# Four graph layers on eight cores: the last three items in an order of their own, and the scale chain of layers 4 and 5 on two engines

## The chip, the cores and the metric

The kernel runs on all eight cores of one Trainium2 chip, each core with an eighth of the graphs and a copy of the weights; the cores do not exchange anything. The metric is the device time in microseconds of the slowest core.

## What is computed

An input of 128 graphs with 64 nodes and 384 features goes through four residual graph layers, each followed by a layer norm. The first and the fourth have two passes inside, so that there are six passes, numbered 0 to 5. The change touches the fourth layer (passes 4 and 5):

```python
for l in range(L):                      # L = 2: passes 4 and 5
    m_left = h @ W_left[l].T
    m_right = h @ W_right[l].T
    u = (h @ m_left.T) / temper * upper_triangle_of_adj_with_diagonal + (h @ m_right.T) / temper * transposed_upper_triangle
    delta = exp(u) * adj
    attention = delta / (sum(delta, axis=2) + 1e-10)
    ctx = attention @ (h @ W_lin[l].T + b_lin[l])
    h = relu((ctx - mean(ctx)) / (std(ctx, ddof=1) + 0.001) * ln_a[l] + ln_b[l])
x = layernorm(x + h)
```

The kernel does not divide `ctx` by the sum of `delta`. It normalises the undivided context with a scale of 1 / (std + 0.001 * denom), which is the same.

## The kernel before

Two graphs lie side by side on 128 partitions and are one item. A core has 8 items (`PAIRS`), and each pass runs over them; two passes are one stage with 16 items (`RUN`). Items are numbered through the stage and the passes, so that the last stage has items 32 to 47 and `LAST` is 47. Items 32 to 39 are pass 4, items 40 to 47 pass 5. A stage's code is a pipeline written out by hand: in step s every engine does one part of several items, and `item(k)` is the item that entered k steps ago. Each engine has a function `body(s, item)`, and the order of the calls in it is the order on the engine. Engines wait for one another through semaphores, one per result (`Count`).

In the last stage one item goes through these parts. TensorE turns the input (`transpose_x`), and every second step it makes a `feature_major` product for two items, once with the left matrix (m = 0) and in the next step with the right one (m = 1): 27 matmuls, since every product is done in three parts (`three`). ScalarE keeps the result (`m_kept`). `product` gives u for both triangles; VectorE's `take_logits` applies the masks that GpSimd made (`umask`), ScalarE takes the exponential, and VectorE's `mask` multiplies by the edges and sums up. TensorE turns the result (`transpose_delta`), ScalarE copies it (`take_delta_t`). `value` is the product with W_lin in nine matmuls; ScalarE copies it out of PSUM, GpSimd adds the bias (`add_bias`), and TensorE's `context` multiplies both. VectorE takes statistics of the context and centres it (`take_context`: `ctx_statistics`, `ctx_aggregate`, `centre`), `guard` adds 1e-10 to the sum, GpSimd's `ctx_scale` makes the scale in four one-column operations, and VectorE applies it (`scale_and_offset`). In pass 5 VectorE then adds the input (`residual`), takes statistics (`z_statistics`, `z_aggregate`), GpSimd makes the outer layer norm's scale and shift in three one-column operations (`z_scale`), ScalarE applies them (`finish`), and SyncE stores the result.

The lags set what meets in a step: in step s TensorE's `product`, `transpose_delta` and `context` are those of item(4), `value` that of item(3), GpSimd's `ctx_scale` that of item(5), and `scale_and_offset`, `residual` and `finish` those of item(6). The products of all items of the stage go through one PSUM bank (47's has its own), the contexts through another (`CTX_BANK`, bank 1), the values through a third (`LIN_BANK`, bank 6). `context` of an item therefore waits until VectorE has centred the one before. For items 46 and 47 the bodies have exceptions (`n == LAST`, `item(3) == LAST`): the product of 47 comes right behind that of 46, and GpSimd scales these two a step early. Steps are s = 0 to 21; the last one in which TensorE, ScalarE, VectorE and GpSimd have work for the items below 45 in the usual order is s = 16.

## Time and profile before

| | |
|---|---|
| time, median of 3 runs | 400.23 us (397.35 to 400.45) |
| the profiled execution | 397.95 us |
| its span on the slowest core | 396.2 us (cores 393.0 to 396.2) |
| TensorE matmuls busy | 358.4 us (90%) |
| VectorE, ScalarE, GpSimd busy | 267.8, 209.1, 214.3 us |

The span is from the first to the last instruction of a core; the time is some 1.75 us longer. In the rows below PE is TensorE, DVE VectorE, ACT ScalarE and POOL GpSimd. A line such as L1104 is that of the kernel before; where a helper makes the operation, all its uses have one line.

### The profile page before, as it was taken

The numbers are of one execution on the slowest core, as the hardware profiler recorded it, in microseconds if no ns is written. First come the engines' busy times: TensorE is split into PE (matmuls) and PEld (weight loads), VectorE is DVE, ScalarE is ACT, GpSimd is POOL, SyncE is SP. The second block draws the span as 40 slices with busy tenths as digits, with TensorE's granted clock in tenths as the row PEclk, the third lists the DMA queues.
The fourth block names the chain that finished last, engine by engine and source line by source line (L and its number), as shares of the span: only waits on it lengthen the run. The fifth ranks groups of instructions, "written<-read, shape, count | busy, mean of one in ns | idle before, by whom it ended". The sixth has DMA issues, their size and how long they took to land.

```text
span 396.2 us, 9351 instructions; the slowest of 8 cores (393.0 to 396.2 us)
## 1 busy us (share of the span) xinstructions
PE 358.4 (90%) x3206; PEld 319.6 (81%) x3206; DVE 267.8 (68%) x738; ACT 209.1 (53%) x450; POOL 214.3 (54%) x413
## 2 busy tenths in 40 slices
PE   7589999998989998999999999888999999999960
PEld 4477888887778988899999999777889889898930
DVE  3418887788798888877776777456446574656684
ACT  4625665655645374554547565654474545444322
POOL 7054454626646543444445567557646464667775
PEclk9989999999999999999999999999999999999985
DMA  8942602320300222113131311333022000001102
GB/s 197 223 151 65 108 4 65 124 67 6 105 6 3 66 49 84 26 45 86 26 85 25 85 26 25 93 97 95 2 74 67 17 8 13 8 14 48 36 21 79
DMA packets 21119, 24.04 MB, mean 61 GB/s; under 512 B 11344, under 2 KB 18000, under 8 KB 21072
## 3 DMA queue, kind: packets, MB, share of 16 engines
q1 hardware_dynamic: 21072, 23.44, 22.2%
q8 instruction: 26, 0.43, 0.5%
q14 instruction: 21, 0.17, 0.2%
HBM read 18.62 MB, written 1.57 MB: 51 GB/s over the span
## 4 chain that ended last, share of the span: by engine, by line
PE 68%; issue 7%; ACT 7%; POOL 6%; DVE 6%; DMA 3%; SPq 1%; POOLq 0%; DVEq 0%; ACTq 0%
PE bank L474 47%; PE bank L744 3%; DMA w_raw<-in_weights 3%; PE bank L675 3%; PE bank L658 3%; PE bank L508 3%; PE bank L546 3%; PE bank L542 2%; PE bank L630 2%; ACT w_hi L809 2%; POOL attn_work L1508 1%; POOL zln L1465 1%; ACT hidden_or_k L935 1%; ACT attn_work L850 1%; PE bank L558 1%
## 5 line engine op out<-in xcount | busy, mean ns | idle before, releaser
L474 PE MATMUL bank<-w_hi,xt_hi 128*128 128x384 f32 x240 | 87.4, 364 | 6.0 <-ACT attn_work L850 2.6
L474 PE MATMUL bank<-xt_hi,w_hi 128*128 128x256 f32 x288 | 82.9, 288 | 0.0
L474 PE MATMUL bank<-w_hi,xt_lo 128*128 128x384 f32 x240 | 81.1, 338 | 0.0
L474 PE MATMUL bank<-w_lo,xt_hi 128*128 128x384 f32 x240 | 81.1, 338 | 0.0
L474 PE MATMUL bank<-xt_lo,w_hi 128*128 128x256 f32 x288 | 79.8, 277 | 0.0
L474 PE MATMUL bank<-xt_hi,w_lo 128*128 128x256 f32 x288 | 79.8, 277 | 0.0
L1021 DVE TENSOR_TENSOR xt_lo<-bank,xt_hi 128x384 fp32r<-128x384 f32 x48 | 26.5, 552 | 54.1 <-ACT whole_inputs L797 37.6
L474 PEld LDWEIGHTS bank<-xt_hi,w_hi 128*128 128x128 f32 x288 | 54.1, 188 | 3.2 <-issue 3.1
L474 PEld LDWEIGHTS bank<-xt_lo,w_hi 128*128 128x128 f32 x288 | 54.2, 188 | 0.0
L474 PEld LDWEIGHTS bank<-xt_hi,w_lo 128*128 128x128 f32 x288 | 54.1, 188 | 0.0
L474 PEld LDWEIGHTS bank<-w_hi,xt_hi 128*128 128x128 f32 x240 | 45.5, 190 | 10.0 <-DVE xt_lo L1021 3.0
L474 PEld LDWEIGHTS bank<-w_lo,xt_hi 128*128 128x128 f32 x240 | 45.7, 191 | 0.0
L474 PEld LDWEIGHTS bank<-w_hi,xt_lo 128*128 128x128 f32 x240 | 45.5, 190 | 0.0
L1462 POOL TENSOR_SCALAR zln<-zmv 128x1 f32<-128x1 f32 x32 | 7.7, 242 | 65.1 <-DVE zmv L1124 64.6
L1029 DVE TENSOR_TENSOR w_lo<-w_raw,w_hi 128x384 fp32r<-128x384 f32 x48 | 31.0, 678 | 12.0 <-ACT w_hi L809 12.0
L850 ACT ACTIVATE attn_work<-bank 64x384 f32<-64x384 f32 x64 | 31.1, 485 | 14.7 <-PE bank L474 14.0
L1560 POOL TENSOR_TENSOR attn_work<-attn_work,top 128x384 f32<-128x384 f32 x32 | 26.6, 832 | 21.5 <-DVE top L1269 19.7
L1508 POOL TENSOR_TENSOR attn_work<-attn_work,vec 128x384 f32<-128x384 f32 x32 | 32.7, 1046 | 4.4 <-ACT attn_work L850 4.3
L908 ACT ACTIVATE attn_work<-attn_work 128x384 f32<-128x384 f32 x32 | 16.5, 523 | 32.6 <-POOL attn_work L1560 32.6
L822 ACT ACTIVATE normed<-z,zln 128x384 f32<-128x384 f32 x31 | 22.0, 711 | 21.2 <-POOL zln L1468 21.1
L1594 POOL TENSOR_TENSOR graph_work<-graph_work,vec 128x384 f32<-128x384 f32 x16 | 16.0, 1001 | 31.0 <-ACT graph_work L997 31.0
L792 ACT ACTIVATE xt_hi<-bank 128x384 fp32r<-128x384 f32 x48 | 23.4, 490 | 15.9 <-PE bank L508 15.3
(137 smaller groups left out, 767.1 us busy)
## 6 DMA issues: line engine op xcount, KB each, us to landing
w_raw<-in_weights SPq DMA_DIRECT2D x18, 576.0 KB, 4.4
v_in<-v_kept_tile SPq DMA_DIRECT2D x64, 49.5 KB, 2.0
vec<-in_vectors SPq DMA_DIRECT2D x6, 288.0 KB, 5.1
normed<-in_x SPq DMA_DIRECT2D x8, 192.0 KB, 10.9
edges<-in_adj SPq DMA_DIRECT2D x48, 32.0 KB, 1.7
out<-normed SPq DMA_DIRECT2D x8, 192.0 KB, 1.9
vec<-in_vectors SPq DMA_DIRECT2D x2, 480.0 KB, 7.1
vec<-in_vectors SPq DMA_DIRECT2D x4, 192.0 KB, 6.6
```

What stands on the lines that cost most here:

```text
L474: last = nc.tensor.matmul(outp, l(c), r(c), start=(c == 0 and k == 0), stop=(c == C - 1 and k == 2))
L508: last = nc.tensor.transpose(turned(n)[:, c * P:(c + 1) * P], source(n)[:, c * P:(c + 1) * P], ident[:, :])
L546: last = nc.tensor.matmul(bank[:, CTX_BANK[2], 0:D], delta_t[:, b], lin_values[:, b], start=True, stop=True)
L792: nc.scalar.activation(xt_hi[:, n % 4].rearrange("p c i -> p (c i)"), turned(n), ACT.Copy).then_inc(xt_hi_ready.sem, 1)
L822: nc.scalar.activation(target(n), z_of(n), ACT.Identity, bias=zln[:, n % 2, 2:3], scale=zln[:, n % 2, 1:2]).then_inc(fin_ready.sem, 1)
L850: last = nc.scalar.activation(values[to, n % 2, g * D:(g + 1) * D], bank[halves[g], m, 0:D], ACT.Copy)
L908: nc.scalar.activation(probs[:, 2 * first:2 * end], shifted[:, 2 * first:2 * end], ACT.Exp, scale=SCALE[n // PAIRS]).then_inc(probs_ready[ ...
L1021: nc.vector.tensor_tensor(xt_lo[:, n % 4].rearrange("p c i -> p (c i)"), turned(n), xt_hi[:, n % 4].rearrange("p c i -> p (c i)").bitcast( ...
L1029: nc.vector.tensor_tensor(w_lo[:, w, c], w_raw[:, m % RAW, c], w_hi[:, w, c].bitcast(fp32), ALU.subtract).then_inc(weights_lo, 1)
L1508: nc.gpsimd.tensor_tensor(both, both, vec[:, n // PAIRS % 2, g], ALU.add).then_inc(sides_kept[g].sem, 1)
L1560: nc.gpsimd.tensor_tensor(shifted[:, slots], scores[:, slots], top[:, n % 2, slots].unsqueeze(2).broadcast_to([P, count, N]), ALU.subtract ...
L1594: nc.gpsimd.tensor_tensor(lin_values[:, n % 2], lin_values[:, n % 2], vec[:, n // PAIRS % 2, 0], ALU.add).then_inc(lin_kept.sem, 1)
```

## The change

Two things change. First, in passes 4 and 5 GpSimd's `ctx_scale` makes only the square root of the variance; VectorE makes the rest in a new function, `scale_of`, ahead of every `scale_and_offset`: a `tensor_scalar` (root times a constant, plus `denom`, which `guard` now multiplies by 0.001 at once) and a `reciprocal`. This holds for all 16 items of the last stage. Second, steps 17 and 18 are written out for items 45 to 47 in a function `end(s)` on each engine, and steps 19 to 21 have no work left but the stores. Item 47 has banks of its own for its value and its context, VectorE adds the bias of items 46 and 47 straight out of PSUM (`keep_lin`), and item 47's `finish` is done by VectorE (`finish_last`). The `body` functions lose their exceptions for the last items. The core of the diff:

```diff
+        LAST_CTX_BANK, LAST_LIN_BANK = 7, 3
...
-        ln_step = [Count(f"ln_step{k}", REL if k == 2 else GRAPH) for k in range(3)]
+        ln_step = [Count(f"ln_step{k}", DIGCN) for k in range(2)]
+        ln_root = Count("ln_root", REL)
+        ln_sum = Count("ln_sum", REL)
...
-                    sp.wait_ge(*fin_ready.upto(n))
+                    sp.wait_ge(*((last_ready, 1) if n == LAST else fin_ready.upto(n)))
...
                 pe.wait_ge(*delta_parts_ready.upto(n))
-                if centred.has(n - 1):
+                if n == LAST:
+                    pe.wait_ge(*xt_lo_ready.upto(n))
+                elif centred.has(n - 1):
                     pe.wait_ge(*centred.upto(n - 1))
...
+                def end(s):
+
+                    if s == RUN + 1:
+                        product(LAST - 2)
+                        features(LAST - 1, 1, range(C - 1))
+                        transpose_delta(LAST - 2)
+                        features(LAST - 1, 1, (C - 1,))
+                        context(LAST - 2)
+                    elif s == RUN + 2:
+                        product(LAST - 1)
+                        value(LAST - 1, 0, lin_bank(LAST - 1))
+                        transpose_delta(LAST - 1)
+                        product(LAST)
+                        context(LAST - 1)
+                        value(LAST, 0, lin_bank(LAST))
+                        transpose_delta(LAST)
+                        context(LAST)
...
+                    if s == RUN + 1:
+                        exponentials(LAST - 2)
+                        take_delta_t(LAST - 2)
+                        keep_features(LAST - 1, 1)
+                        finish(LAST - 4)
+                        finish(LAST - 3)
+                    elif s == RUN + 2:
+                        exponentials(LAST - 1)
+                        take_delta_t(LAST - 1)
+                        exponentials(LAST)
+                        take_delta_t(LAST)
+                        finish(LAST - 2)
+                        finish(LAST - 1)
...
-                    nc.vector.tensor_scalar(denom[:, b], dsum[:, b], 1e-10, None, ALU.add
+                    nc.vector.tensor_scalar(denom[:, b], dsum[:, b], 1e-10, 1e-3, ALU.add, ALU.mult
...
+            def scale_of(n):
+
+
+                b = n % 2
+                dve.wait_ge(*ln_root.upto(n))
+                dve.wait_ge(*denom_ready.upto(n))
+                nc.vector.tensor_scalar(ln[:, b, 2:3], ln[:, b, 1:2], (float(D) / (D - 1)) ** 0.5, denom[:, b],
+                                        ALU.mult, ALU.add).then_inc(ln_sum.sem, 1)
+                dve.wait_ge(*ln_sum.upto(n))
+                if offset.has(n - 2):
+                    dve.wait_ge(*offset.upto(n - 2))
+                nc.vector.reciprocal(ln[:, b, 6:7], ln[:, b, 2:3]).then_inc(ln_scale.sem, 1)
+
             def scale_and_offset(n):
+                if n // PAIRS in REL:
+                    scale_of(n)
...
+            def finish_last(n):
+                dve.wait_ge(*zln_scale.upto(n))
+                dve.wait_ge(*z_mean.upto(n))
+                nc.vector.tensor_scalar(target(n), z_of(n), zmv[:, n % 2, 0:1], zln[:, n % 2, 1:2],
+                                        ALU.subtract, ALU.mult).then_inc(last_ready, 1)
...
+                def keep_lin(n):
+
+                    dve.wait_ge(*value_ready[0].upto(n))
+                    dve.wait_ge(*ctx_ready.upto(n - 2))
+                    nc.vector.tensor_tensor(lin_values[:, n % 2], bank[:, lin_bank(n), 0:D], layer_vector(n, 0), ALU.add
+                                            ).then_inc(lin_kept.sem, 1)
+
+                def normalise(n):
+                    scale_and_offset(n)
+                    residual(n)
+                    z_statistics(n)
+                    z_aggregate(n)
+
+                def end(s):
+
+                    if s == RUN + 1:
+                        take_logits(LAST - 2)
+                        mask(LAST - 2)
+                        scale_and_offset(LAST - 4)
+                        guard(LAST - 2)
+                        residual(LAST - 4)
+                        z_statistics(LAST - 4)
+                        z_aggregate(LAST - 4)
+                        normalise(LAST - 3)
+                        take_context(LAST - 2)
+                    elif s == RUN + 2:
+                        take_logits(LAST - 1)
+                        mask(LAST - 1)
+                        guard(LAST - 1)
+                        normalise(LAST - 2)
+                        keep_lin(LAST - 1)
+                        take_logits(LAST)
+                        mask(LAST)
+                        take_context(LAST - 1)
+                        guard(LAST)
+                        keep_lin(LAST)
+                        normalise(LAST - 1)
+                        take_context(LAST)
+                        normalise(LAST)
+                        finish_last(LAST)
...
-                    nc.gpsimd.tensor_scalar(at[0], var, float(D) / (D - 1), None, ALU.mult
-                                            ).then_inc(ln_step[0].sem, 1)
-                    pool.wait_ge(*ln_step[0].upto(n))
-                    nc.gpsimd.tensor_tensor(at[1], at[0], plus_half[:, :], ALU.pow).then_inc(ln_step[1].sem, 1)
-                    pool.wait_ge(*ln_step[1].upto(n))
-                    pool.wait_ge(*denom_ready.upto(n))
-                    nc.gpsimd.tensor_scalar(at[2], denom[:, b], 1e-3, at[1], ALU.mult, ALU.add
-                                            ).then_inc(ln_step[2].sem, 1)
-                    pool.wait_ge(*ln_step[2].upto(n))
-                    nc.gpsimd.tensor_tensor(at[6], at[2], minus_one[:, :], ALU.pow).then_inc(ln_scale.sem, 1)
+                    nc.gpsimd.tensor_tensor(at[1], var, plus_half[:, :], ALU.pow).then_inc(ln_root.sem, 1)
...
+                    if s == RUN + 1:
+                        make_masks(LAST - 1)
+                        ctx_scale(LAST - 3)
+                        z_scale(LAST - 4)
+                        z_scale(LAST - 3)
+                        ctx_scale(LAST - 2)
+                    elif s == RUN + 2:
+                        make_masks(LAST)
+                        z_scale(LAST - 2)
+                        for n in (LAST - 1, LAST):
+                            ctx_scale(n)
+                            z_scale(n)
```

On VectorE, in the step that holds items 46 and 47 (the sum of item 46's masked exponentials is the first row, `dsum`; `denom` is `guard`, `y_b` `scale_and_offset`, `z` `residual`). Before:

```order
L1052 ISA dsum 128x1
L1349 TENSOR_TENSOR graph_work<-bank,graph_work 128x128
L1355 TENSOR_TENSOR graph_work<-graph_work 128x64
L1104 SCALAR_TENSOR_TENSOR y_b<-y,ln,vec 128x384
L1051 TENSOR_TENSOR graph_work<-graph_work,edges 128x64
L1052 ISA graph_work,dsum<-graph_work,edges 128x64
L1052 ISA dsum 128x1
L1067 TENSOR_SCALAR denom<-dsum 128x1
L1113 SCALAR_TENSOR_TENSOR z<-y_b,normed 128x384
L1084 BN_STATS stats<-bank 128x6
```

And in the changed kernel:

```order
L1107 ISA dsum 128x1
L1122 TENSOR_SCALAR denom<-dsum 128x1
L1160 TENSOR_SCALAR ln<-ln,denom 128x1
L1165 RECIPROCAL ln<-ln 128x1
L1174 SCALAR_TENSOR_TENSOR y_b<-y,ln,vec 128x384
L1183 SCALAR_TENSOR_TENSOR z<-y_b,normed 128x384
L1188 BN_STATS zstats<-z 128x6
L1194 BN_AGGR zmv<-zstats 128x2
L1443 TENSOR_TENSOR graph_work<-bank,vec 128x384
L1425 TENSOR_TENSOR graph_work<-bank,graph_work 128x128
L1431 TENSOR_TENSOR graph_work<-graph_work 128x64
```

Item 47's logits (L1349, now L1425) stood right behind item 46's mask; now the whole normalisation of item 45 and `keep_lin` of item 46 (L1443) stand between.

On TensorE, the end of the program (`bank<-w_hi,xt_hi` and its like are `value`, `ident` is `transpose_delta`, `128x384` from `graph_work` alone is `context`, `m_kept` is `product`). Before:

```order
L546 MATMUL bank<-graph_work 128x384
L744 MATMUL bank<-m_kept,whole_inputs 64x128 x12
L474 MATMUL bank<-w_hi,xt_hi 128x384
L474 MATMUL bank<-w_lo,xt_hi 128x384
L474 MATMUL bank<-w_hi,xt_lo 128x384
...
L527 MATMUL bank<-ident,graph_work 128x128
L546 MATMUL bank<-graph_work 128x384
L527 MATMUL bank<-ident,graph_work 128x128
L546 MATMUL bank<-graph_work 128x384
```

And in the changed kernel, from the end of `value` of item 46:

```order
L486 MATMUL bank<-w_hi,xt_lo 128x384
L541 MATMUL bank<-ident,graph_work 128x128
L760 MATMUL bank<-m_kept,whole_inputs 64x128 x6
L562 MATMUL bank<-graph_work 128x384
L486 MATMUL bank<-w_hi,xt_hi 128x384
...
L486 MATMUL bank<-w_hi,xt_lo 128x384
L541 MATMUL bank<-ident,graph_work 128x128
L562 MATMUL bank<-graph_work 128x384
```

The products of 46 and 47 stood together ahead of `value` of 47; now `value` of 47 stands behind the context of 46, and `value` of 46 has moved from the step before to the place behind its product.

On GpSimd, the end of the program from item 47's scale on (`ln` is `ctx_scale`, `zln` `z_scale`). Before, items 45, 46 and 47 have their z operations there:

```order
L1491 TENSOR_SCALAR ln<-mv 128x1
L1494 TENSOR_TENSOR ln<-ln,plus_half 128x1
L1497 TENSOR_SCALAR ln<-denom,ln 128x1
L1500 TENSOR_TENSOR ln<-ln,minus_one 128x1
L1462 TENSOR_SCALAR zln<-zmv 128x1
L1465 TENSOR_TENSOR zln<-zln,minus_half 128x1
L1468 TENSOR_SCALAR zln<-zmv,zln 128x1
```

In the changed kernel the rows of items 46 and 47 are these:

```order
L1603 TENSOR_TENSOR ln<-mv,plus_half 128x1
L1572 TENSOR_SCALAR zln<-zmv 128x1
L1575 TENSOR_TENSOR zln<-zln,minus_half 128x1
L1578 TENSOR_SCALAR zln<-zmv,zln 128x1
L1603 TENSOR_TENSOR ln<-mv,plus_half 128x1
L1572 TENSOR_SCALAR zln<-zmv 128x1
L1575 TENSOR_TENSOR zln<-zln,minus_half 128x1
L1578 TENSOR_SCALAR zln<-zmv,zln 128x1
```

The scale of item 47 stood ahead of the z operations of 45 and 46; its root now stands behind those of 46.

## Rows read from the trace of the kernel before

**Rows 1.** Page, part 1: busy time, share of span, instructions of each engine.

```profile
PE 358.4 (90%) x3206; PEld 319.6 (81%) x3206; DVE 267.8 (68%) x738; ACT 209.1 (53%) x450; POOL 214.3 (54%) x413
```

**Rows 2.** Windows: length, then busy time by engine, clock, DMA, in one step.

```profile
337.28:344.01 6.73, 6.73 (x57) 6.01 (x58) 3.28 (x12) 3.08 (x9) 3.62 (x8) 1.00 0.06 12
```

**Rows 3.** VectorE timeline, passes 4 and 5: start, duration, operation, [idle before, releaser].

```profile
350.25 0.56 DVE L1021 TENSOR_TENSOR xt_lo<-bank,xt_hi 128x384 fp32r<-128x384 f32 x1 [3.02 <-ACT whole_inputs L797]
...
363.70 0.56 DVE L1021 TENSOR_TENSOR xt_lo<-bank,xt_hi 128x384 fp32r<-128x384 f32 x1 [1.69 <-ACT whole_inputs L797]
```

**Rows 4.** VectorE timeline, last 23 us.

```profile
373.14 0.08 DVE L1052 DVE_READ_ACCUMULATOR2_ANT dsum<- 128x1 f32 x1
...
374.98 0.18 DVE L1124 BATCH_NORM_AGGREGATE zmv<-zstats 128x2 f32<-128x6 f32 x1
377.04 0.56 DVE L1084 BATCH_NORM_STATS2 stats<-bank 128x6 f32<-128x384 f32 x1 [1.88 <-PE bank L546]
...
378.39 0.28 DVE L1349 TENSOR_TENSOR graph_work<-bank,graph_work 128x128 f32<-128x128 f32 x1
...
379.54 0.29 DVE L1349 TENSOR_TENSOR graph_work<-bank,graph_work 128x128 f32<-128x128 f32 x1
...
381.82 0.57 DVE L1084 BATCH_NORM_STATS2 stats<-bank 128x6 f32<-128x384 f32 x1 [0.39 <-PE bank L546]
...
387.19 0.60 DVE L1104 SCALAR_TENSOR_TENSOR y_b<-y,ln,vec 128x384 f32<-128x384 f32 x1
...
389.11 0.60 DVE L1104 SCALAR_TENSOR_TENSOR y_b<-y,ln,vec 128x384 f32<-128x384 f32 x1
...
390.33 0.56 DVE L1118 BATCH_NORM_STATS2 zstats<-whole_inputs 128x6 f32<-128x384 f32 x1
390.93 0.18 DVE L1124 BATCH_NORM_AGGREGATE zmv<-zstats 128x2 f32<-128x6 f32 x1
```

**Rows 5.** Groups by line and shape on VectorE: busy time, mean ns, idle before.

```profile
L1141 DVE TENSOR_TENSOR attn_work<-bank,vec 128x384 f32<-128x384 f32 x16 | 8.6, 544 | 0.0
L1286 DVE RECIPROCAL hinv<-bank 128x12 f32<-128x12 f32 x16 | 3.7, 230 | 13.4 <-PE bank L675 13.4
L1067 DVE TENSOR_SCALAR denom<-dsum 128x1 f32<-128x1 f32 x16 | 2.3, 147 | 0.1
L1280 DVE TENSOR_SCALAR nonzero<-biggest 128x12 f32<-128x12 f32 x8 | 2.2, 270 | 0.3
```

**Rows 6.** GpSimd timeline, last 14 us.

```profile
383.07 0.55 POOL L1494 TENSOR_TENSOR ln<-ln,plus_half 128x1 f32<-128x1 f32 x1
...
390.58 0.21 POOL L1462 TENSOR_SCALAR zln<-zmv 128x1 f32<-128x1 f32 x1
...
391.89 0.22 POOL L1462 TENSOR_SCALAR zln<-zmv 128x1 f32<-128x1 f32 x1
```

**Rows 7.** ScalarE timeline, last 22 us.

```profile
374.77 0.81 ACT L985 ACTIVATE m_kept<-bank 128x768 f32<-128x768 f32 x1 [1.95 <-PE bank L474]
...
393.16 0.71 ACT L822 ACTIVATE normed<-whole_inputs,zln 128x384 f32<-128x384 f32 x1 [0.61 <-POOL zln L1468]
```

**Rows 8.** TensorE timeline: near the start, and the last 18 us.

```profile
19.06 0.69 PE L474 MATMUL bank<-w_hi,xt_hi 128*128 128x384 f32 x1 [2.24 <-ACT attn_work L850]
...
21.79 0.45 PE L474 MATMUL bank<-w_hi,xt_lo 128*128 128x384 f32 x1
...
378.39 0.44 PE L474 MATMUL bank<-w_hi,xt_hi 128*128 128x384 f32 x1
...
379.88 0.34 PE L474 MATMUL bank<-w_hi,xt_lo 128*128 128x384 f32 x1
...
383.35 1.17 PE L546 MATMUL bank<-graph_work 128*128 128x384 f32 x2 [1.47 <-DVE y L1095]
```

**Rows 9.** Windows of one microsecond; the third number from the end is the granted clock.

```profile
18.00:19.00 1.00, 0.00 (x0) 0.00 (x0) 0.71 (x2) 0.96 (x3) 0.00 (x0) 0.80 1.08 264
...
384.00:385.00 1.00, 0.52 (x1) 0.00 (x0) 0.96 (x3) 0.00 (x0) 0.84 (x2) 0.50 0.03 8
```

More of the change, by code:

```diff
@@ L512, in value @@
             def value(n, m, bk):
-                if value_ready[m].has(n - 1) and not (m == 2 and n == 1):
+                if n == LAST:
+                    pe.wait_ge(*m_out[0].upto(n))
+                elif value_ready[m].has(n - 1) and not (m == 2 and n == 1):
                     read = value_raw[m] if m < 2 else own_kept
@@ L746, in product, with features @@
                     last.then_inc(u_ready.sem, 1)
-                def body(s, item):
-                    n = item(4)
-                    if n is not None and n != LAST:
-                        product(n)
-                    if item(3) == LAST:
-                        product(LAST)
-                    m, first = batch_at(s, item)
-                    if first is not None:
+                def features(first, m, chunks=range(C)):
+                    if 0 in chunks:
                         pe.wait_ge(*xt_lo_ready.upto(first + 1))
@@ L765, in body @@
                             pe.wait_ge(*qk_kept[1].upto(first - 1))
-                        feature_major(TWO_AT[m], first, m).then_inc(m_ready[m].sem, 2)
-                    if item(3) == LAST:
-                        value(LAST, 0, LIN_BANK)
+                    last = feature_major(TWO_AT[m], first, m, chunks)
+                    if C - 1 in chunks:
+                        last.then_inc(m_ready[m].sem, 2)
+                def end(s):
[14 more added lines that the diff above has]
+                        context(LAST)
+                def body(s, item):
+                    if s > RUN:
+                        return end(s)
+                    n = item(4)
+                    if n is not None:
+                        product(n)
+                    m, first = batch_at(s, item)
+                    if first is not None:
+                        features(first, m)
                     if n is not None:
@@ L772, in body @@
                         transpose_x(item(0))
-                    if item(3) is not None and item(3) != LAST:
+                    if item(3) is not None:
                         if item(3) % PAIRS == 0:
                             weights_split(item(3) // PAIRS, 2)
-                        value(item(3), 0, LIN_BANK)
+                        value(item(3), 0, lin_bank(item(3)))
                     if n is not None:
@@ L1363, in body @@
                 def body(s, item):
                     layer_begins(2, s - 3)
+                    if s > RUN:
+                        return end(s)
                     n, ended = item(4), item(6)
                     norm = ended is not None and ended // PAIRS in NORMED
-                    if n is not None and n != LAST:
+                    if n is not None:
                         take_logits(n)
                         mask(n)
-                    if item(3) == LAST:
-                        take_logits(LAST)
@@ L1388, in body @@
                         take_lo(item(0))
-                    if n is not None and n < LAST - 1:
+                    if n is not None:
                         take_context(n)
@@ L1474, in ctx_scale @@
                 b = n % 2
-                if offset.has(n - 2):
+                if n // PAIRS in DIGCN and offset.has(n - 2):
                     pool.wait_ge(*offset.upto(n - 2))
+                elif ln_sum.has(n - 2):
+                    pool.wait_ge(*ln_sum.upto(n - 2))
                 var, at = mv[:, b, 1:2], [ln[:, b, k:k + 1] for k in range(8)]
@@ L1612, in body @@
+                    if item(5) is not None:
                         ctx_scale(item(5))
[L1613 to L1616 removed]
                     if item(6) is not None and item(6) // PAIRS in NORMED:
                         z_scale(item(6))
[L1619 removed]
+                    if n is not None:
                         add_bias(n)
```

77 lines of the change are left out of this document (38 added, 39 removed).

## The prediction

> **What bounds the kernel now.** I read the busy shares first, then the windows of one step in the last third, then the timelines of VectorE, ScalarE, GpSimd and TensorE over the last 25 us. TensorE is busy 358.4 us of a span of 396.2 [rows 1]. A window of one step there holds 6.73 us of TensorE work in 6.73 us, beside 3.28 us of VectorE and 3.62 of GpSimd [rows 2]. So until about 373 us a change on VectorE or GpSimd is hidden, unless it outgrows VectorE's wait ahead of the low half of a transposed item: 3.02 us in layer 4, 1.69 in layer 5 [rows 3].
>
> After that the bound moves. VectorE waits 1.88 us for TensorE ahead of 377.04 and 0.39 ahead of 381.82, and stands otherwise only for fractions of a microsecond up to 391.11, where the last z_aggregate ends (390.93 plus 0.18) [rows 4]. GpSimd's z operations for the last two items run from 390.58 on, three in 1.31 us [rows 6], ScalarE's last finish ends at 393.87 [rows 7], and the store fills the rest to 396.2. The tail from 373 on is therefore mostly VectorE's list, with a GpSimd and ScalarE appendix of 393.87 - 391.11 = 2.76 us.
>
> **The change, step by step.** *Scale chain.* Sixteen items lose three GpSimd operations, and VectorE gets two one-column operations each, `tensor_scalar` and `reciprocal`. Neither stands in this trace. Nearest are the one-column `tensor_scalar` of L1067, 0.147 us, and the 12-column reciprocal of L1286 (out of PSUM), 0.230 [rows 5]. I take 0.15 plus 0.17, and 0.04 after each for the wait on VectorE itself: as z_statistics to z_aggregate, 0.60 from start to start for 0.56 busy [rows 4]. That is 0.40 us a pair. Bounds: 0.08 each as the accumulator read [rows 4], 0.24 with the waits; 0.27 and 0.23 [rows 5], 0.58 with the waits. For items 32 to 42 this falls into the wait of [rows 3] and costs nothing; without that cover it would cost 0.40 a step. The edit of `denom` adds a second operation to an instruction that is there already: nothing. GpSimd's chain shrinks to one root of 0.55 [rows 6], on an engine that waits in the steady steps: nothing there, too.
>
> *Tail.* I go down VectorE's new list from the sum of item 45's masked exponentials, at 373.14 in both kernels, since nothing ahead of it moves. Three block lengths come from [rows 4]: the statistics of a context, 377.04 to 378.39, 1.35; logits and mask with ScalarE's exponential between, 378.39 to 379.54, 1.15; scale_and_offset to z_aggregate, 387.19 to 389.11, 1.92 (with the pair, 2.32).
>
> - Item 43: 0.40 + 1.94 (374.98 less 373.14, plus 0.10 to the next start; guard of 45 included): 375.48. Item 44, moved up by a step: 377.80. Here VectorE fills the 1.88 us in which it used to wait.
> - Context of 45, 1.35: 379.15. TensorE has it by 375.7, since `value` of 46 no longer stands ahead of it. Logits and mask of 46, 1.15, plus 0.2, because ScalarE's finish of 44 (0.71 [rows 7], released by GpSimd about 1.4 after z_aggregate of 44) now stands ahead of the exponential: 380.50. Guard: 380.6.
> - Item 45's normalisation, 2.32: 382.9. Only then `keep_lin` of 46, a row of 0.544 like L1141 [rows 5], 0.48 to the next start: 383.4. TensorE's context of 46 waits for it, so it starts at about 383.5, and `value` of 47 is queued behind it. (`keep_lin` does in one operation out of PSUM what ScalarE's copy and GpSimd's addition did for items 46 and 47; both engines wait there anyway, so what they lose gains nothing.)
> - Logits and mask of 47: 384.55. The context of 46 needs 1.17 [rows 8] and is there at 384.8. Statistics, 1.35, and guard: 386.2.
> - `keep_lin` of 47 needs `value` of 47, nine matmuls from about 384.7 on. At full clock they take 1.65 (378.39 to the last one's start at 379.88 and its share); at half clock 3.0 (19.06 to 21.79 and its share) [rows 8]. Half clock: 387.8, and VectorE stands 1.6 us. Full clock: 386.4. I go on with half clock, and with full clock in brackets: after `keep_lin` 388.3 (386.8).
> - Item 46's normalisation, 2.32: 390.6 (389.1). Context of 47, 1.35: 391.95 (390.45).
> - The pair of 47 waits for its root on GpSimd, which stands behind the three z operations of 46. z_aggregate of 46 starts 0.10 before its block is over, at 390.5, and takes 0.18; with 0.1 for the hand-over (my estimate, from the 0.04 that VectorE needs to itself) GpSimd starts at 390.8, takes 1.31 as from 390.58 to 391.89, then 0.55 for the root [rows 6]: 392.65, so VectorE goes on at 392.7 (391.2).
> - Pair and normalisation of 47, 2.40 to its very end: 395.1 (393.6). Hand-over and GpSimd's sum and power, 0.1 + 0.3 + 0.55 (a power is taken as the root; the sum as the 0.3 that 1.31 leaves it): 396.05 (394.55). `finish_last` on VectorE instead of ScalarE: no such row; I take 0.56 as the 128x384 rows of L1141 have it, between 0.15 (one column) and 0.71 (ScalarE's finish). End: 396.65 (395.15), against 393.87.
>
> So the tail grows by 2.8 us at half clock, 1.3 at full clock. In short: 2.27 us of waits and about 1.2 of the appendix are won; paid are five pairs (2.0), two `keep_lin` (1.0), the wait for the last root (0.75), for `value` of 47 (1.6), for the context of 46 (0.25), 0.2 on ScalarE, and 0.5 because the exponential of 47 no longer runs beside other work of VectorE.
>
> **The two open prices.** For the clock: TensorE's dense work ended at 380.2 before, and the granted clock in 384 to 385 is 0.50, which is 1.2 of 2.4 GHz; near the start it was 0.80 in 18 to 19, in a wait of 2.24 us up to 19.06 [rows 8, 9]. In the changed order features still end near 374.7, ScalarE keeps them by 375.7 (0.81 from 374.77 before [rows 7], with 45's transpose copied first), product and `value` of 46 end near 378.2, and then TensorE waits for the mask of 46 until 380.6 and, after 0.8 us of product, for `keep_lin` until 383.5. That is emptier than either row, so half clock is the likelier.
>
> By the Trainium skill (TensorE: Matmul & The Clock Gate, "What's actually happening") the throttled clock is the default and activity releases it. The trace agrees [rows 8, 9]; by that rule alone the sum is the one with 2.8.
>
> The Trainium skill (VectorE: DVE Perf Modes, "Mode 2×_2P — use both read ports for one tensor") lets a single-source fp32 `tensor_scalar` between SBUF tensors run at twice the rate of a two-source operation. No row here shows one of 384 columns; as an estimate from that page `finish_last` would take 0.35 and the sum would be 2.6.
>
> **Rivals.**
> 1. Full clock in `value` of 47: +1.3, 399.25 on the profiled run's basis. For it: a wait of 1.47 us ahead of the last context only began to show in its 1.17 [rows 8]. Against it: the emptier list above.
> 2. Faster: the won waits are kept. The pairs cost 0.24, the root of 47 and `value` of 47 are there in time, `finish_last` is 0.15: 1.3 - 0.8 - 0.75 - 0.4 = -0.65, or 397.3. If, besides, GpSimd's freed time let VectorE's steps shrink (its rows show nothing of that kind), perhaps -2, or 396. This is also the case in which the split does what it says, a shorter way from variance to scale. Against it: VectorE, which takes that chain over, has no gap left.
> 3. Slower: the pairs show in the steady steps. Place: the low half of a transposed item on VectorE (L1021). Price: 16 x 0.40 = 6.4 us, so 397.95 + 2.8 + 6.4 = 407. It decides once VectorE's wait there is under 0.40 us; it is 1.69 or more [rows 3].
> 4. Slower by the tail alone: pairs at 0.58 (+0.9) and `finish_last` at 0.71: +3.9, 401.9; over the 1% bound only with a further late step of the same size that I don't see.
>
> **How the numbers follow.** The profiled execution took 397.95 us (span 396.2 and 1.75 around it). It is 2.28 under the median of the runs shown, 400.23, which lie between 397.35 and 400.45. The likeliest case gives 397.95 + 2.8 = 400.75 on its basis, and 403.0 on the median's. As the changed kernel's runs will spread in the same way, I say 401.5, somewhat nearer the first. Range: 0.1 (full clock, cheap pairs and finish) to 3.9 (half clock, dear ones) on bases 397.35 to 400.45 gives 397.5 to 404.4; I give 398.0 to 404.5.
>
> Chances: half clock 0.55, full clock 0.26, rival 2 0.08, rival 3 0.04, rival 4 or something like it 0.07. About 1% is what a measurement of this kernel can tell from no change, 4 us. Of rival 2 a third ends beyond that, 0.03 faster. Rivals 3 and 4, and a little of the half-clock case with run spread, make 0.12 slower. The rest, 0.85, is within 1%.
>
> **What would show it.** Steady steps unchanged at 6.73 us, with VectorE's wait ahead of L1021's successor about 0.4 shorter. Rows of `tensor_scalar` and `reciprocal` of one column near 0.15 and 0.17. VectorE nearly without waits from 371 to 391; the context of 46 near 383.5; `value` of 47 as nine matmuls over 3.0 us at a granted clock of 0.50; a wait of VectorE for it of about 1.6; the last root 0.75 after VectorE asks for it; the last `tensor_scalar` on VectorE ends near 396.6. The prediction is wrong if VectorE is not the chain that ends last, if a step before 371 us is longer, or if the context of 46 runs before item 45 is normalised.

## The result and the profile after

| | before | changed |
|---|---|---|
| median of 14 runs each | 398.17 us | 402.38 us |
| ratio, disturbed runs left out | 1 | 1.0084 (1.0060 to 1.0108) |
| profiled execution | 397.95 us | 402.29 us |
| its span (cores) | 396.2 us (393.0 to 396.2) | 400.5 us (396.7 to 400.5) |

Two of the 14 runs before and three of those changed fell into a slower state and took 417 to 446 us; the medians count them, the ratios leave them out.

The change costs 0.8%, some 3.3 us. The interval lies clear of 1, so this is a loss; it is one that the prediction counted as within 1%, though the interval reaches a little over that bound. The 402.38 us lie 0.9 above the forecast of 401.5 and inside its range.

To see where the time went I cut every core's part of the profiled execution at one row that both kernels have, the anchor: the accumulator read of item 45's masked sum (373.14 in [rows 4]). What is ahead of it is the **head**, and from it to the end of the last `finish` is the **tail**; the store follows. Over eight cores the mean head is 371.8 us in both kernels. The mean tail is 20.60 us before (20.58 to 20.73) and 24.06 changed (23.77 to 24.37), and the store takes 2.31 and 2.34. So the whole loss, +3.46 us, is in the tail. (The heads of single cores lie between 370.1 and 374.2 us. In the two profiled executions the slowest core's differs by 1.05 us, and that much of the 4.3 us between them is chance.)

The span and the busy shares from the page of the changed kernel:

```profile
span 400.5 us, 9347 instructions; the slowest of 8 cores (396.7 to 400.5 us)
...
PE 363.1 (91%) x3206; PEld 322.6 (81%) x3206; DVE 276.1 (69%) x773; ACT 207.5 (52%) x447; POOL 189.0 (47%) x363
```

A window of one steady step of it, in the form of [rows 2]:

```profile
344.72:351.45 6.73, 6.73 (x56) 6.01 (x54) 3.66 (x14) 3.08 (x9) 2.11 (x4) 1.00 0.06 13
```

Against [rows 1] VectorE gained 8.3 us and GpSimd lost 25.3. The step is 6.73 us as in [rows 2]; in it VectorE is 0.38 busier and GpSimd 1.51 less. VectorE's timeline (start, duration, operation, [idle before, releaser]) shows the steady steps in two rows, and then the tail:

```profile
344.58 0.56 DVE L1076 TENSOR_TENSOR xt_lo<-bank,xt_hi 128x384 fp32r<-128x384 f32 x1 [2.48 <-ACT whole_inputs L835]
...
364.76 0.56 DVE L1076 TENSOR_TENSOR xt_lo<-bank,xt_hi 128x384 fp32r<-128x384 f32 x1 [1.14 <-ACT whole_inputs L835]
...
374.19 0.08 DVE L1107 DVE_READ_ACCUMULATOR2_ANT dsum<- 128x1 f32 x1
374.19 0.21 DVE L1160 TENSOR_SCALAR ln<-ln,denom 128x1 f32<-128x1 f32 x1
374.43 0.16 DVE L1165 RECIPROCAL ln<-ln 128x1 f32<-128x1 f32 x1
374.70 0.62 DVE L1174 SCALAR_TENSOR_TENSOR y_b<-y,ln,vec 128x384 f32<-128x384 f32 x1
...
379.10 0.53 DVE L1139 BATCH_NORM_STATS2 stats<-bank 128x6 f32<-128x384 f32 x1
...
381.40 0.35 DVE L1106 TENSOR_TENSOR graph_work<-graph_work,edges 128x64 f32<-128x64 f32 x1 [0.45 <-ACT graph_work L877]
...
384.47 0.54 DVE L1443 TENSOR_TENSOR graph_work<-bank,vec 128x384 f32<-128x384 f32 x1
...
386.81 0.57 DVE L1139 BATCH_NORM_STATS2 stats<-bank 128x6 f32<-128x384 f32 x1 [0.65 <-PE bank L562]
...
389.35 0.56 DVE L1443 TENSOR_TENSOR graph_work<-bank,vec 128x384 f32<-128x384 f32 x1 [1.04 <-PE bank L486]
...
394.21 0.21 DVE L1160 TENSOR_SCALAR ln<-ln,denom 128x1 f32<-128x1 f32 x1 [0.53 <-POOL ln L1603]
...
396.56 0.18 DVE L1194 BATCH_NORM_AGGREGATE zmv<-zstats 128x2 f32<-128x6 f32 x1
397.73 0.48 DVE L1199 TENSOR_SCALAR normed<-whole_inputs,zmv,zln 128x384 f32<-128x384 f32 x1 [0.99 <-POOL zln L1575]
```

The wait ahead of the low half of a transposed item is 0.54 to 0.55 shorter than in [rows 3] (2.48 for 3.02 in pass 4, 1.14 for 1.69 in pass 5, the prediction's layers 4 and 5): it took in the pair. From the anchor (here 374.19) to the end of `z_aggregate` of 47 it was 17.97 us in [rows 4] and is 22.55 now. The wait of 1.88 ahead of a context is gone (the row at 379.10 has none), but VectorE now waits for the context of 46 (0.65), for `value` of 47 (1.04) and for the last root (0.53). The appendix behind `z_aggregate` fell from 2.76 us to 1.47 (398.21 less 396.74).

TensorE's timeline of the changed kernel has the other side of the two middle waits:

```profile
381.95 0.47 PE L541 MATMUL bank<-ident,graph_work 128*128 128x128 f32 x1 [2.48 <-DVE dsum L1107]
...
385.15 1.62 PE L562 MATMUL bank<-graph_work 128*128 128x384 f32 x2 [1.25 <-DVE graph_work L1443]
386.00 1.09 PE L486 MATMUL bank<-w_hi,xt_hi 128*128 128x384 f32 x1
...
388.97 0.34 PE L486 MATMUL bank<-w_hi,xt_lo 128*128 128x384 f32 x1
```

Windows of the same stretch have the granted clock (third number from the end):

```profile
382.00:385.00 3.00, 1.91 (x13) 1.28 (x13) 2.76 (x9) 0.44 (x2) 0.28 (x2) 0.50 0.18 66
...
386.00:388.00 2.00, 2.00 (x7) 1.70 (x6) 1.28 (x6) 0.00 (x0) 0.26 (x1) 0.50 0.00 0
388.00:389.00 1.00, 1.00 (x6) 1.00 (x5) 0.31 (x2) 0.00 (x0) 0.29 (x1) 0.61 0.00 0
389.00:390.00 1.00, 0.42 (x3) 0.11 (x1) 0.65 (x2) 0.50 (x3) 0.00 (x0) 1.00 0.00 0
```

TensorE waits 2.48 us, and the granted clock behind that wait is 0.50. It stays there through the context of 46 and most of `value` of 47 and is back for the last two of its nine matmuls (0.34 us each).

That is core 3. On all eight cores the context of 46 took 1.62 us. On cores 0, 4 and 5 the clock fell only in the second wait, the one for `keep_lin`: the product of 47 ahead of it still took 0.88, as at full clock, against 1.55 on the others. The cores also differ in when the clock came back, and with it in how long `value` of 47 took (start of its first matmul to the end of its last):

| core | 4 | 1 | 7 | 3 | 2 | 6 | 5 | 0 |
|---|---|---|---|---|---|---|---|---|
| `value` of 47, us | 3.06 | 3.09 | 3.20 | 3.31 | 3.38 | 3.45 | 3.65 | 3.65 |
| tail, us | 23.77 | 23.81 | 23.91 | 24.02 | 24.09 | 24.15 | 24.36 | 24.37 |

The tail less `value` of 47 is 20.70 to 20.72 on every core: what the clock adds there, the tail takes over in full.

### The profile page after: what moved, and what is told of

It reads as the page before. It is cut to its first block, busy times and chain, and to the rows that moved or that the text cites. A ratio compares the mean times of both kernels' runs of the same rounds, so it can differ in the third digit from the quotient of the medians.

```text
span 400.5 us, 9347 instructions; the slowest of 8 cores (396.7 to 400.5 us)
## 1 busy us (share of the span) xinstructions
PE 363.1 (91%) x3206; PEld 322.6 (81%) x3206; DVE 276.1 (69%) x773; ACT 207.5 (52%) x447; POOL 189.0 (47%) x363
## 4 chain that ended last, share of the span: by engine, by line
PE 67%; DVE 9%; issue 8%; ACT 7%; POOL 5%; DMA 2%; SPq 1%; POOLq 0%; DVEq 0%; ACTq 0%
PE bank L486 46%; PE bank L520 3%; PE bank L691 3%; PE bank L674 3%; PE bank L760 3%; PE bank L562 3%; PE bank L558 2%; PE bank L646 2%; DMA w_raw<-in_weights 2%; ACT w_hi L847 2%; POOL attn_work L1611 1%; DVE y_b L1174 1%; ACT hidden_or_k L973 1%; DVE zstats L1188 1%; POOL zln L1575 1%
## 5 line engine op out<-in xcount | busy, mean ns | idle before, releaser
L486 PE MATMUL bank<-w_hi,xt_hi 128*128 128x384 f32 x240 | 88.7, 370 | 5.5 <-DVE w_lo L1091 2.7
L1697 POOL TENSOR_TENSOR graph_work<-graph_work,vec 128x384 f32<-128x384 f32 x14 | 14.1, 1004 | 42.6 <-ACT graph_work L1054 42.6
```

Of the source, the lines that this page charges most:

```text
L486: last = nc.tensor.matmul(outp, l(c), r(c), start=(c == 0 and k == 0), stop=(c == C - 1 and k == 2))
L1697: nc.gpsimd.tensor_tensor(lin_values[:, n % 2], lin_values[:, n % 2], vec[:, n // PAIRS % 2, 0], ALU.add).then_inc(lin_kept.sem, 1)
```

## The experiments

My theory: the tail is VectorE's list, lengthened by the pairs and `keep_lin` and by waits for a TensorE that runs at half clock on operands that VectorE hands it late. Rivals: the loss is the split of the scale chain alone; the pairs also cost in the steady steps; the end of GpSimd's chain sets it. All tails below are means over the eight cores of one profiled execution, to be read against 20.60 (before) and 24.06 (changed); ratios are to the kernel before.

**The two halves apart.** scale_only is the kernel before with the split alone; order_only is the changed kernel with GpSimd's four operations back.

The edit of scale_only, which order_only has the other way round:

```diff
+                if n // PAIRS in REL:
+                    scale_of(n)
...
-                    nc.gpsimd.tensor_tensor(at[6], at[2], minus_one[:, :], ALU.pow).then_inc(ln_scale.sem, 1)
+                    nc.gpsimd.tensor_tensor(at[1], var, plus_half[:, :], ALU.pow).then_inc(ln_root.sem, 1)
```

> Only the scale chain of the change, in the old order of the last items. The tail is counted on each core from the sum of item 45's masked exponentials on VectorE to the end of the last finish, as the mean of eight cores: 20.60 us before, 24.06 in the changed kernel; the time ahead of it is 371.8 us on the mean in both. My theory: VectorE's list sets the tail, so the pairs of items 44 to 47 (0.51 us each as measured) lie on it, 0.39 of one falls into a wait, and GpSimd's shorter queue gives about 0.7 back at the end: tail 21.5 (+0.9), time +0.9 us, head unchanged. Rival, GpSimd's chain was the tail's bound and its relief wins: tail 19.9 or less. Rival, the pairs show in the steady steps: head +5 us.

> Only the new order of items 45 to 47 with its banks, with the old chain of four GpSimd operations. Tail and head counted as for the scale chain alone. My theory: the order alone carries the loss. VectorE saves five pairs (2.5 us) but waits for GpSimd's chain behind z_scale: about 0.7 ahead of item 45's normalisation, 0.4 ahead of 46's, 2.2 instead of 0.5 ahead of 47's. Tail 23.8 (+3.2 over the kernel before). Rival, the pairs on VectorE carry it: tail near 21.5.

scale_only: tail 21.51 (21.50 to 21.53), ratio 1.0020 (0.9999 to 1.0041). order_only: tail 23.51 (22.88 to 23.78), ratio 1.0084 (1.0052 to 1.0116). So the split costs 0.91 in the old order, and 0.55 (24.06 less 23.51) in the new one, where it also takes away waits. The 0.55 hangs on the clock, too: on the cores on which `value` of 47 took 3.65 or 3.66, the tails are 23.76 to 23.78 in order_only and 24.36 and 24.37 in the changed kernel, 0.59 apart. By the ratio the two kernels cannot be told apart. Two rows of order_only on VectorE's timeline:

```profile
386.34 0.56 DVE L1426 TENSOR_TENSOR graph_work<-bank,vec 128x384 f32<-128x384 f32 x1 [1.39 <-PE bank L484]
...
392.10 0.62 DVE L1157 SCALAR_TENSOR_TENSOR y_b<-y,ln,vec 128x384 f32<-128x384 f32 x1 [1.96 <-POOL ln L1593]
```

The wait for `value` of 47 is there without the split, and the last scale, made whole on GpSimd, comes 1.96 us late instead of 0.53. What order_only holds is what costs: +2.91 by itself. That is the order with its banks, and with it VectorE's two `keep_lin` and its last finish, which were not tried apart.

**Is it the place of `keep_lin`, or the clock?** lin_first hands TensorE the value of 46 ahead of item 45's normalisation. warm keeps TensorE busy with 18 and 16 matmuls, whose result nobody reads, while it would wait.

lin_first, in VectorE's `end`:

```diff
-                        normalise(LAST - 2)
                         keep_lin(LAST - 1)
+                        normalise(LAST - 2)
```

warm, in TensorE's `end`:

```diff
                         value(LAST - 1, 0, lin_bank(LAST - 1))
+                        pe.wait_ge(*m_out[0].upto(LAST))
+                        fill(18)
                         transpose_delta(LAST - 1)
                         product(LAST)
+                        fill(16)
```

> The changed kernel with one call moved: VectorE keeps item 46's value ahead of item 45's normalisation instead of behind it. My theory: TensorE's context of 46 and value of 47 were queued behind that call; moved up, they run beside the normalisation of 45, VectorE's waits for the context of 46 (0.65) and for value of 47 (1.04) go, most of them: tail 22.5 against 24.06. Rival, the sum of VectorE's operations alone sets the tail and the waits come back elsewhere: tail 23.8 to 24.1.

> The changed kernel with 18 and 16 idle matmuls (of w_hi and xt_hi, 256 columns, into an unused half of bank 4) in TensorE's two waits, ahead of the transposition of item 46's delta and ahead of its context. The output is unchanged. My theory: the granted clock stays at 1.00, context of 46 takes 0.9 instead of 1.6 and value of 47 1.65 instead of 3.1, so VectorE's waits of 0.65 and 1.04 go: tail 22.4 against 24.06. Rival, the clock is not what makes it late, but the place in the queue: tail 23.5 or more. If the idle matmuls themselves run late, the transposition of 46 is late by their excess, under 0.5.

lin_first: tail 22.18 (22.16 to 22.20), ratio 1.0050 (1.0028 to 1.0071). warm: tail 22.32 (22.31 to 22.34), ratio 1.0048 (1.0025 to 1.0071). TensorE's timeline of lin_first, the context of 46 on core 2:

```profile
382.06 1.65 PE L562 MATMUL bank<-graph_work 128*128 128x384 f32 x2
```

The same on core 0:

```profile
379.76 0.91 PE L562 MATMUL bank<-graph_work 128*128 128x384 f32 x2
```

VectorE's on core 2, the pair of 45 and the statistics of context 46:

```profile
380.71 0.20 DVE L1160 TENSOR_SCALAR ln<-ln,denom 128x1 f32<-128x1 f32 x1
...
384.32 0.56 DVE L1139 BATCH_NORM_STATS2 stats<-bank 128x6 f32<-128x384 f32 x1
```

And of warm:

```profile
383.98 0.88 PE L562 MATMUL bank<-graph_work 128*128 128x384 f32 x2
384.40 0.63 PE L486 MATMUL bank<-w_hi,xt_hi 128*128 128x384 f32 x1
...
386.08 0.34 PE L486 MATMUL bank<-w_hi,xt_lo 128*128 128x384 f32 x1
```

At full clock the context of 46 takes 0.88 instead of 1.62 and `value` of 47 is through in 2.02 (384.40 to 386.42) instead of 3.31 (386.00 to 389.31): worth 1.74 us. In lin_first the context on core 2 is as slow as in the changed kernel (1.65), but TensorE starts it while VectorE still has item 45 to normalise, and VectorE no longer waits for it (384.32): worth 1.88. Either repair takes back about half of the loss. No run has both edits, but lin_first shows what the second would add: without the wait for `keep_lin` the clock stayed up on cores 0, 1 and 5 (context 0.91, `value` of 47 2.02), and their tails are 22.16 to 22.18, no shorter than the 22.18 to 22.20 of the others. Where the value is handed on early, the clock costs nothing there. The 1.58 us that lin_first still lies above the kernel before were not taken apart.

**Do the pairs cost in the steady steps?** steady_pad puts two more 128x384 operations on VectorE in each step up to item 42.

```diff
+                for k in range(2 if n < LAST - 4 else 0):
...
+                    nc.vector.tensor_tensor(pad[:, :], vec[:, n // PAIRS % 2, 0], vec[:, n // PAIRS % 2, 1], ALU.add
```

> The changed kernel with two more additions of 128x384 on VectorE into a scratch tile behind the scale of each of the items 32 to 42, about 1.2 us a step, over twice what the pair costs. The output is unchanged. My theory: VectorE waits there for TensorE longer than that, so neither the pair nor this shows: head 371.8 (within the 0.7 by which heads differ from run to run), tail 24.1. Rival, VectorE's steps are on the path already: head +13 us, or +6 if half of it is hidden.

Head 371.2 us, tail 24.29, ratio 1.0093 (1.0073 to 1.0113). VectorE's timeline, the same wait as above:

```profile
349.39 0.56 DVE L1079 TENSOR_TENSOR xt_lo<-bank,xt_hi 128x384 fp32r<-128x384 f32 x1 [1.66 <-ACT whole_inputs L838]
...
362.85 0.56 DVE L1079 TENSOR_TENSOR xt_lo<-bank,xt_hi 128x384 fp32r<-128x384 f32 x1 [0.32 <-ACT whole_inputs L838]
```

The wait shrank by another 0.8 and the head did not grow: work of VectorE up to that size is free there. The longer tail is the clock's doing: less `value` of 47 (3.36 to 3.66 there) it is 20.69 to 20.74, as in the changed kernel.

**The last root.** root_first makes both roots ahead of the z operations of 46.

```diff
                         for n in (LAST - 1, LAST):
                             ctx_scale(n)
+                        for n in (LAST - 1, LAST):
                             z_scale(n)
```

> The changed kernel with GpSimd's root of item 47 ahead of the three z operations of item 46 instead of behind them. My theory: VectorE's last wait for the root (0.53) goes, and nothing else moves: tail 23.5 against 24.06. Rival, GpSimd is then late with the z operations of 46 and 47 and gives it back: tail 24.0 or more.

Tail 23.77 (23.38 to 23.90), ratio 1.0107 (1.0062 to 1.0152). VectorE's timeline has no wait for the root any more, but this one for `value` of 47:

```profile
387.24 0.56 DVE L1443 TENSOR_TENSOR graph_work<-bank,vec 128x384 f32<-128x384 f32 x1 [1.38 <-PE bank L486]
```

It was 1.04 on the changed kernel's profiled core, but here `value` of 47 took 3.65 instead of 3.31. The mean tail won 0.29, not 0.5. Less `value` of 47 the tail is 20.23 to 20.25 on every core, against 20.70 to 20.72: at the same clock the edit is worth 0.47, as its theory has it, and the clock hid the rest. By the ratio it cannot be told from the changed kernel.

**A version with the waits filled.** Since VectorE's list bounds the tail, I took the pairs off it (order_only's chain), gave `keep_lin` back to ScalarE and GpSimd as before the change, and put TensorE's parts of 46 and 47 side by side, so that both values are made before it waits for the mask of 46.

spread, against order_only, in TensorE's `end` and then in VectorE's:

```diff
                         value(LAST - 1, 0, lin_bank(LAST - 1))
-                        transpose_delta(LAST - 1)
                         product(LAST)
-                        context(LAST - 1)
                         value(LAST, 0, lin_bank(LAST))
+                        transpose_delta(LAST - 1)
                         transpose_delta(LAST)
+                        context(LAST - 1)
                         context(LAST)
...
                         guard(LAST - 1)
-                        normalise(LAST - 2)
-                        keep_lin(LAST - 1)
                         take_logits(LAST)
                         mask(LAST)
+                        normalise(LAST - 2)
                         take_context(LAST - 1)
                         guard(LAST)
-                        keep_lin(LAST)
-                        normalise(LAST - 1)
                         take_context(LAST)
+                        normalise(LAST - 1)
```

ScalarE copies both values behind the exponentials, and its `finish` of 44 goes behind that. GpSimd's list there is both `add_bias`, `z_scale` of 45, both `ctx_scale`, both `z_scale`. spread_split is spread with the split chain. spread2 makes 47's value with `keep_lin` on VectorE, behind the mask of 47, and moves two z operations:

```diff
-                        z_scale(LAST - 3)
...
                         add_bias(LAST - 1)
-                        add_bias(LAST)
-                        z_scale(LAST - 2)
+                        z_scale(LAST - 3)
                         for n in (LAST - 1, LAST):
                             ctx_scale(n)
-                        for n in (LAST - 1, LAST):
+                        for n in (LAST - 2, LAST - 1, LAST):
                             z_scale(n)
```

spread3 is spread2 with `z_scale` of 45 ahead of the two `ctx_scale` again.

> A version meant to be better than both: the old scale chain on GpSimd, the old way of the bias (ScalarE's copy, GpSimd's addition), own banks for 47 as in the changed kernel, and another order of the last two steps: TensorE does product and value of 46 and 47 ahead of both transpositions, VectorE takes the logits and masks of 46 and 47 together and normalises 45 behind them, then both contexts, then the normalisations of 46 and 47; GpSimd scales 46 and 47 ahead of their z operations. My theory, VectorE's list sets the tail: without pairs and without keeping values it adds up to 16.3 us from the sum of item 45's exponentials, with about 0.6 of waits for GpSimd's chain and 1.5 to 1.8 at the end: tail 18.7 (-1.9 against before), time -0.5%. Rival, some wait that I don't see (GpSimd's queue, which has every chain again) takes it back: tail 20 or more.

> The same better order, with the scale chain split between GpSimd's root and VectorE's pair for all 16 items. My theory: five pairs of 0.51 come onto VectorE's list and the 0.6 of waits for GpSimd go: tail 20.6, no better than before, 1.9 worse than the same order with the chain on GpSimd. Rival, the split shortens the way to each normalisation, as GpSimd's queue is the tail's bound in this order: tail 18 or less.

> The better order again, mended by what its trace shows: there two bias additions of GpSimd (2.26 us) run beside scale_and_offset and residual of item 45 on VectorE, which take 1.27 and 1.23 instead of 0.62 and 0.56, and GpSimd's z operations of 45 stand ahead of the scale of 46 (a wait of 0.55). Here VectorE keeps item 47's value itself (0.48 more on its list) ahead of item 45's normalisation, GpSimd adds the bias of 46 right behind the scale of 45, while VectorE works on logits of 64 columns, and the z operations of 44 and 45 go behind the scales. My theory: the doubled durations come from both engines reading two SBUF tensors at once; without that overlap both operations take 0.62 and 0.56 (1.3 us less), the waits for GpSimd (0.18, 0.55 and 0.15) go: tail 18.5 against 20.25, and 20.60 before; time -0.5%. Rival, the doubling has another cause (the order, the bank) and stays: tail 20.

> The mended better order with one call moved: GpSimd makes the z operations of item 45 ahead of the scales of 46 and 47 instead of behind them. In the mended order they stood, with those of 46, ahead of those of 47, and VectorE's last operation waited 1.67 us for GpSimd instead of 0.98. My theory: that wait falls to 1.0 (0.7 less), and the scale of 46 comes about 0.3 late for VectorE, as GpSimd's operations of 45 end at about 0.3 after the variance of 46: tail 19.6 against 20.00. Rival, the scales of 46 and 47 are later by all of the 1.3 us that the z operations take: tail 20.3 or more.

| | expected | tail us | ratio |
|---|---|---|---|
| spread | 18.7 | 20.25 (20.23 to 20.27) | 1.0011 (0.9991 to 1.0030) |
| spread_split | 20.6 | 21.22 (21.21 to 21.24) | 1.0004 (0.9987 to 1.0021) |
| spread2 | 18.5 | 20.00 (19.98 to 20.02) | 0.9982 (0.9968 to 0.9996) |
| spread3 | 19.6 | 19.78 (19.73 to 19.81) | 0.9962 (0.9940 to 0.9983) |

The first three missed by 0.6 to 1.55 us; spread and spread2 came out at their rivals' figures. spread's timeline of VectorE, from the normalisation of 45:

```profile
380.38 1.27 DVE L1165 SCALAR_TENSOR_TENSOR y_b<-y,ln,vec 128x384 f32<-128x384 f32 x1 [0.18 <-POOL ln L1599]
381.69 1.23 DVE L1174 SCALAR_TENSOR_TENSOR z<-y_b,normed 128x384 f32<-128x384 f32 x1
```

And of GpSimd:

```profile
380.25 2.26 POOL L1693 TENSOR_TENSOR graph_work<-graph_work,vec 128x384 f32<-128x384 f32 x2
```

Beside GpSimd's two additions `scale_and_offset` took 1.27 us instead of 0.62, and `residual` 1.23 instead of 0.56: 1.32 of the 1.55 missed. In spread2 they run apart and take 0.60 and 0.56, so the lengthening is gone as its theory has it. But 47's 64-column addition meets the one that is left, and the z operations of 45 and 46 stand ahead of 47's: 0.64 and 0.69 of the 1.50 missed. VectorE's timeline of spread2, core 1:

```profile
378.17 0.87 DVE L1422 TENSOR_TENSOR graph_work<-graph_work 128x64 f32<-128x64 f32 x1
...
380.15 0.60 DVE L1165 SCALAR_TENSOR_TENSOR y_b<-y,ln,vec 128x384 f32<-128x384 f32 x1
...
390.80 0.48 DVE L1190 TENSOR_SCALAR normed<-whole_inputs,zmv,zln 128x384 f32<-128x384 f32 x1 [1.67 <-POOL zln L1565]
```

And GpSimd's on that core:

```profile
377.94 1.01 POOL L1694 TENSOR_TENSOR graph_work<-graph_work,vec 128x384 f32<-128x384 f32 x1
```

spread3 brings the last wait back to 0.99 and is the fastest: 0.4% under the kernel before, with an interval clear of 1. The versions differ from the kernel before in many calls at once, and only the steps between them were tried apart. spread_split's tail is 0.97 longer than spread's, about what the split costs the old order. GpSimd's additions meet other operations in it than in spread, and lengthen VectorE's by 0.87 instead of 1.32 us, so the pairs by themselves cost more than the 0.97. Its ratio does not show the difference; the interval of each is 0.2% wide to either side, about 0.8 us.

## Why the prediction was right, and where it was off

**Right.** Steady steps are unchanged (6.73 us, equal mean heads, and steady_pad with over twice the load; rival 3 is out). VectorE's list with its waits makes the tail, and its last operation ends it. The context of 46 waits for `keep_lin` of 46 behind item 45's normalisation, and TensorE is at half clock when it comes; lin_first and warm each take away one half of that step. The clock does not hang on `keep_lin` alone: on five cores it was down by the product of 47, behind the wait for the mask of 46 (2.48 us), and on three it fell only in the wait for `keep_lin`. Rival 1 (full clock) did not occur; warm made it so, and its gain of 1.74 stands against the 1.5 between the two cases of the prediction. Rival 2 did not occur either: for the waits won, others came (0.65, 1.04 and 0.53). Rival 4 came half way: the pair lies between 0.40 and its 0.58, the last finish is not dearer, and the mean tail grew by 3.46, between 2.8 and its 3.9.

**Off: sizes.** On the profiled core the tail was forecast as 23.51 (396.65 less 373.14) and took 24.02. Stretch by stretch, both from the anchor:

| up to the start of | forecast | measured | step |
|---|---|---|---|
| context of 45 | 4.66 | 4.91 | +0.25 |
| logits of 46 | 6.01 | 6.23 | -0.03 |
| pair of 45 | 7.46 | 7.83 | +0.15 |
| `keep_lin` of 46 | 9.76 | 10.28 | +0.15 |
| statistics of context 46 | 11.66 | 12.62 | +0.44 |
| `keep_lin` of 47 | 14.66 | 15.16 | -0.46 |
| pair of 46 | 15.16 | 15.63 | -0.03 |
| statistics of context 47 | 17.46 | 18.08 | +0.15 |
| pair of 47 | 19.56 | 20.02 | -0.16 |
| end of `z_aggregate` | 21.96 | 22.55 | +0.13 |
| end of the last `finish` | 23.51 | 24.02 | -0.08 |

- The first mis-sized term is the **pair**, "0.40 us": it is 0.51 (374.19 to 374.70). The groups of VectorE by line and shape:

```profile
L1160 DVE TENSOR_SCALAR ln<-ln,denom 128x1 f32<-128x1 f32 x16 | 3.3, 209 | 0.5 <-POOL ln L1603 0.5
L1165 DVE RECIPROCAL ln<-ln 128x1 f32<-128x1 f32 x16 | 2.6, 164 | 0.6
```

  The reciprocal is near my 0.17, but this `tensor_scalar`, with one operand per partition, takes 0.209, not the 0.147 of L1067 [rows 5], which has constants only (whether that is the reason was not tried), and the hand-over is 0.03 behind the first and 0.11 behind the second, not 0.04. Five pairs: +0.55, as much as the whole miss of 0.51.
- The **context of 46**, "needs 1.17", took 1.62. I took a row [rows 8] that lies between the full-clock 0.88 of warm and the half-clock 1.65 of lin_first, although the same ledger puts half clock on the work behind it. The wait is 0.65 instead of 0.25.
- The **wait for `value` of 47**, 1.6 forecast, is 1.04. The value ends 0.50 later than forecast, but VectorE arrives 1.06 later, so the other misses came off this wait. The forecast counted the nine matmuls from the end of the context of 46; the first of them starts 0.77 ahead of that end (386.00, and 385.15 plus 1.62). So the dear context and the cheap value (+0.44 and -0.46 in the table) cancel, and that the whole is closer than its terms is luck. So is the core: `value` of 47 took 3.06 to 3.65 on the eight, and the tail with it.
- The root's wait was 0.53 for 0.75.
- Rival 3's price, 16 pairs on top of the tail's, counted the five pairs of the tail twice; the steady steps have 11, 4.4 us instead of 6.4.
- The **last finish** on VectorE took 0.48; the row-based value was 0.56. By the Trainium skill (VectorE: DVE Perf Modes, "Mode 2×_2P — use both read ports for one tensor") the estimate was 0.35; the measurement lies between the two and nearer the row.

The profiled core's tail grew by 3.29 (24.02 less 20.73), the mean of the cores by 3.46; the forecast was 2.78. The 401.5 came out close partly because I set it under the 403.0 of the likeliest case; on the 14 runs of before, 398.17 + 2.8 would be 401.0, and the measured 402.38 is 1.4 above that.

## What to carry to other kernels

In this tail one engine's list is the bound, so each stretch should be asked what that engine hands on late: an operand of 0.5 us kept behind 2.4 us of other work made a TensorE at half clock start late, and sent two waits back. Handed on first, it hid the clock as well. A saving on an engine that waits (25 us of GpSimd here) was worth nothing, and two small operations moved to the bounding engine cost 0.5 us each time. The order that won put TensorE's independent parts next to one another, left the chain on GpSimd, and kept GpSimd's wide additions away from VectorE's 384-column operations with two SBUF inputs; which of these won how much was not tried. And where a clock falls inside the stretch that is compared, cores are better compared at equal clock than by their mean.

## What was not expected of the hardware

VectorE's operations with two SBUF inputs slow down beside a GpSimd 128x384 addition: 0.62 to 1.27 us, 0.56 to 1.23, and a 64-column one in spread2 from 0.23 to 0.87, ending at 379.04 where the addition ends at 378.95. By the Trainium skill (SBUF — State Buffer, "SBUF: two separate sides") such an operation and a GpSimd one take a shared port pair in turn, each for its whole length. The trace agrees: the 64 columns wait out the addition.

With the clock falling inside the tail, the cores of one execution differ: 23.77 to 24.37 in the changed kernel, but 22.31 to 22.34 in warm, and 22.16 to 22.20 in lin_first, where the slow stretch is hidden (its context of 46 took 0.91 us on three cores, 1.32 on one and 1.65 on four). What makes one core's clock come back earlier than another's was not settled.
